# Layer 0's attention: a pair's output product and its addition to the rows, moved by one tick

### What is the reference?

```python
def _L0_xattn_ref(query, key, value, encoding, Wq, bq, Wk, bk, Wv, bv, Wm, bm):
    ...
    q = proj(Wq, bq, query).reshape(b, HD, H, n)
    k = proj(Wk, bk, key).reshape(b, HD, H, n)
    v = proj(Wv, bv, value).reshape(b, HD, H, n)
    ...
    scores = jnp.einsum('bdhn,bdhm->bhnm', q, k) / np.float32(np.sqrt(HD))
    prob = jax.nn.softmax(scores, axis=-1)
    x = jnp.einsum('bhnm,bdhm->bdhn', prob, v)
    out = jnp.einsum('oi,bin->bon', Wm, x.reshape(b, d_model, n)) + bm[None, :, None]
    return out
...
x = x + _L0_xattn_ref(_layernorm(x, axis=-1), ctx_2048, ctx_2048, ...)
```

### What was edited?

TensorE's program issues the output product of a pair at DONE + 15 instead of DONE + 14, and VectorE's program adds it to the rows at DONE + 15 instead of DONE + 14. GpSimd's division stays at DONE + 13.

```diff
@@ TensorE
-                    if (q := a.pair_at(g, DONE + 14)) is not None:
+                    if (q := a.pair_at(g, DONE + 15)) is not None:
                         m_free()
                         pe.wait_ge(a.on_ready, q + 1)
                         nc.tensor.matmul(a.m_ps[:, :], wm[:, :], a.on[:, :, :].rearrange("p b n -> p (b n)"),
                                          start=True, stop=True).then_inc(a.out_done, 1)
```

### What does the profiler show before the change?

One profiled execution on the slowest core, in us unless ns is written; L12 is line 12 of the kernel. 1 busy time (PEld: TensorE's weight loads), 2 busy tenths in 40 slices (PEclk: granted clock), 3 DMA queues, 4 the chain that ended last, 5 costly groups with the idle time before them and its releaser, 6 DMA issues. The chain is left out here.

```text
span 2900.0 us, 46072 instructions
## 1 busy us (share of the span) xinstructions
PE 2294.4 (79%) x14565; PEld 1674.1 (58%) x14574; DVE 1834.8 (63%) x3772; ACT 1523.9 (53%) x3393; POOL 1504.3 (52%) x1491
## 2 busy tenths in 40 slices
PE   4888243967888467499549999976999995999998
PEld 2333021536645333288337777765888884788886
DVE  4777385646435345255558888865888875666565
ACT  0667283652120046344258888865888874344443
POOL 5542103520000244177148888864888882788883
PEclk9999665897999779789769999987999997899999
DMA  5232102533040324233120000011000000233333
GB/s 133 62 88 68 53 0 61 147 122 123 4 180 0 73 59 97 65 91 94 54 79 1 0 0 0 0 38 48 5 5 5 4 1 19 89 112 113 114 114 87
DMA packets 120310, 174.61 MB, mean 60 GB/s; under 512 B 25693, under 2 KB 79869, under 8 KB 117071
## 3 DMA queue, kind: packets, MB, share of 16 engines
q1 hardware_dynamic: 119567, 171.97, 20.6%
q10 hardware_dynamic: 576, 0.52, 0.1%
HBM read 122.45 MB, written 11.48 MB: 46 GB/s over the span
## 5 line engine op out<-in xcount | busy, mean ns | idle before, releaser
L483 DVE TENSOR_REDUCE a_mraw<-a_first_ps 128x4 f32<-128x1024 f32 (+1 forms) x256 | 310.4, 1221 | 149.3 <-PE a_first_ps L334 148.7
L391 ACT ACTIVATE a_et<-a_second_ps 128x1024 f32<-128x1024 f32 x256 | 262.4, 1025 | 160.8 <-PE a_second_ps L352 158.6
L2868 POOL TENSOR_SCALAR a3o_raw<-a3o_raw,a3o_mu,a3o_dev 128x128 f32<-128x128 f32 x320 | 305.4, 968 | 4.8 <-issue 4.8
L2868 POOL TENSOR_SCALAR a3x_raw<-a3x_raw,a3x_mu,a3x_dev 128x128 f32<-128x128 f32 x320 | 284.5, 903 | 4.8 <-issue 4.8
L1696 DVE TENSOR_TENSOR f3e_hidden_low<-f3e_hidden,f3e_hidden_high 128x512 fp32r<-128x512 f32 x96 | 116.9, 1218 | 125.4 <-ACT f3e_hidden_high L1649 125.0
L1560 POOL TENSOR_TENSOR f3e_product<-f3e_silu,f3e_up 128x512 f32<-128x512 f32 x96 | 143.7, 1500 | 72.5 <-PE f3e_u_ps L1576 45.5
L369 PE MATMUL a_o_ps<-a_et,a_vt 128*32 128x256 f32 x2048 | 167.7, 400 | 7.4 <-ACT a_osb L421 6.1
L352 PE MATMUL a_second_ps<-a_qs,a_ks 64*128 64x256 bf16 (+2 forms) x896 | 118.3, 299 | 63.5 <-ACT a_et L391 55.1
L334 PE MATMUL a_first_ps<-a_ks,a_qs 64*128 64x256 bf16 (+2 forms) x1280 | 123.2, 267 | 19.4 <-DMA a_ks<-a_parts 10.3
L352 PEld LDWEIGHTS a_second_ps<-a_qs,a_ks 64*128 64x128 bf16 (+1 forms) x896 | 42.1, 96 | 163.6 <-ACT a_et L391 128.7
L1642 ACT ACTIVATE f3e_silu<-f3e_g_ps 128x512 f32<-128x512 f32 x96 | 57.5, 598 | 144.1 <-PE f3e_g_ps L1576 137.0
(11 more groups left out here) (550 smaller groups left out, 6860.9 us busy)
## 6 DMA issues: line engine op xcount, KB each, us to landing
f_w<-in_f_w SPq DMA_DIRECT2D x16, 1216.0 KB, 8.3
a_qs<-a_parts SPq DMA_DIRECT2D x144, 128.0 KB, 2.4
f_raw<-in_f_w SPq DMA_DIRECT2D x60, 256.0 KB, 3.2
a_ks<-a_parts SPq DMA_DIRECT2D x96, 128.0 KB, 2.4
f3e_spread<-f3e_shares SPq DMA_DIRECT2D x64, 192.0 KB, 3.0
f2e_spread<-f2e_shares SPq DMA_DIRECT2D x36, 256.0 KB, 3.3
f3e_spread<-f3e_shares SPq DMA_DIRECT2D x64, 128.0 KB, 3.2
f_raw<-in_f_w SPq DMA_DIRECT2D x60, 128.0 KB, 3.4
```

Source lines behind the costliest of these rows:

```text
L391: self.nc.scalar.activation(self.et[:, g % self.WAVES_HELD, :, :], self.second_ps[:, :, :], ACT.Exp, scale=self.scale).then_inc(self.e_rea ...
L483: v.tensor_reduce(out, self.first_ps[:, g % 2, :, :].rearrange("p u (c n) -> p u c n", n=N), AX.X, ALU.max).then_inc(self.max_taken, 1)
L2868: mm = nc.gpsimd.tensor_scalar(head, head, mu[:, h:h + 1], dev[:, h:h + 1], ALU.subtract, ALU.mult)
```

### What were the times without the change?

| what | value |
|---|---|
| median of three runs | 2902.39 us |
| the profiled execution's own time | 2901.81 us |
| its span in the profile | 2900.0 us |
| PE busy in the span | 2294.4 us (79%) |
| mean granted TensorE clock | 0.896 |

### What was predicted before the run?

The prediction took the stage as bound by a loop from TensorE's second scores to ScalarE's exponential and back, tick 1.51 us. Gains of 6.0 + 1.4 = 7.4 us from 2902.39 gave 2895.0 us, range 2891.5 to 2899.0.

### Did it help?

Run time stayed within half a per cent, down by 0.45%.

The kernel after takes 2890.01 us (median of five runs, 2887.11 to 2892.21), against 2902.39 us before (2901.69 to 2903.9, five runs). The ratio is 0.9955, with a 95% interval from 0.9945 to 0.9966: faster by about 12.4 us, where 7.4 were forecast.

What follows compares the result with a forecast made beforehand.

Steps and rivals of the forecast that it cites:

- shorter wait for the division, 4 x 1.51: At four of the eight output products, TensorE waits about 0.64 us in place of 2.15: 6.0 us less in all.
- lower clock behind the waits: Behind the stall TensorE ran slower; a shorter stall might give back some 0.4 us each time, 1.4 us for all.
- one more tick of waves goes ahead of the product: In TensorE's order, one more second, first and apply precede the product, reached one tick (1.51 us) later; division not moved.
- nothing is added: Product and addition stay as they are, so no cost is set against the gains of 6.0 + 1.4 = 7.4 us.
- the loop to ScalarE: The stage's bound: from TensorE's second scores to ScalarE's exponential and back, setting a tick of 1.51 us.
- TensorE's wait for the division is the whole loss: TensorE stands 2.15 us for GpSimd's division at four of eight outputs, 8.6 us in all, holding up the next second scores.
- for the last four pairs a tick holds nothing: At the four later outputs the waves run out, and a tick more or less holds nothing.
- the last pair's outputs end the stage at the same distance behind their transfers: At the stage's end, the last pair's outputs keep their distance behind their transfers; nothing is added there.
- the shared PSUM bank, held nearer to the turn of the maxima: Strongest opposing case: product holds the bank one tick nearer that turn; if it slips, four pairs lose a tick each, 2908.4 us.

### Why the direction was right and the size was not

The main cause of the measured outcome: the output product left a tick in which TensorE stood 2.15 us for GpSimd's division, at four pairs, and went to the next tick, where it stands 0.64 us and where ScalarE has 0.82 us of copies more than the tick of 1.51 us holds. Wait and copies now pass at the same time. The period, from one pair's division to the next, fell from 31.57 to 29.22 us at full clock.

Where the stage's gain comes from, in us:

| term | forecast | shown |
|---|---|---|
| shorter wait for the division, 4 x 1.51 | 6.0 | 6.0 (8.6 to 2.6) |
| ScalarE's copies beside the product, 4 x 0.84 (what 1.51 leaves of the period's 2.35) | none | 3.4 |
| lower clock behind the waits | 1.4 | 1.5 |
| a DMA wait in the fourth period | none | 0.2 |
| the stage's tail | none | 1.2 |
| sum | 7.4 | 12.3 |

The two main terms stand apart and add up. From 29.22 us with a wait of 0.64, the kernel with only the copy moved (wait 2.14 us) should have a period of 29.22 + 1.50 = 30.72 us, and has 30.71; the kernel with only the division moved (wait 0.96 us, copies as before) should have 29.22 + 0.32 + 0.84 = 30.38, and has 30.37. VectorE's addition to the rows moved along with the product and was not moved alone; these sums leave nothing for it.

The median fell by 12.4 us. In the two profiled executions the stage ends 13.19 us earlier; 0.86 of that was there before the first product, in the same instructions: from 79.5 to 85.5 us the granted clock was 0.72 before and 1.00 after. The two programs do not differ up to there, and in the experiments' executions it was 0.72, 0.72 and 0.53, so this is put down to the execution and not to the change. The shown terms come from one execution of each kernel, and the times of the kernel after spread over 5.1 us, so that 12.3 meets 12.4 so closely is in part chance.

- **That one more tick of waves goes ahead of the product and the wait falls from 2.15 to 0.64 us: right**, to the hundredth. The division was not moved, so the wait could only lose the tick that TensorE arrives later.
- **That the shorter wait avoids the lower clock, for some 1.4 us: right in all, not in its parts.** After, the granted clock is 1.00 behind all four products; before, it was 0.62, 0.53 and 0.68 behind three. Some 0.4 us was forecast for each of the four; what came of it was 0.27, 1.15 and 0.10 us at three.
- **That nothing is added and the sum is 6.0 + 1.4 us: this step failed.** The sum put ScalarE's part at nothing without a reason; it was 3.4 us. The forecast followed TensorE through its wait and took it that the loop to ScalarE would close as before on the other side. But ScalarE also works in order: before, its bf16 copy and its output copy stood behind the exponential that the wait held up, and came out as a second long tick (exponential to exponential 2.33 us, where 1.51 is the tick). The rows to see it were in the trace before: an idle time of 2.85 us and then four operations of ScalarE without any. With the copy alone put ahead of the exponential, and TensorE's wait still 2.14 us, the period at full clock went from 31.57 to 30.71 us: 0.86 us that are ScalarE's. The median of that kernel, 2898.05 against 2901.26 us beside it, agrees but does not prove it (ratio 0.9984 to 1.0005). The Trainium skill's page "TensorE: Matmul & The Clock Gate" (Part 1) states that ScalarE takes its queue strictly first in, first out; the trace agrees, for before the copy started at 139.55 us, at the end of the exponential, though the rows that it reads were complete at 135.80, and with the copy put ahead it started 0.03 us after its rows (135.97 after 135.94).
- **That TensorE's wait for the division is the whole loss: only in part.** With the division put earlier and the product left where it was, the wait for the division was gone, and yet the period was 30.37 us, against 29.22 for the product one tick later. At its old place the product still stood 0.96 us, in the tick in which ScalarE's copy of the values out of the shared PSUM bank comes, and ScalarE's two other copies were still a tick behind it. That the bank's copy ends this wait is read from the program and from its end, 0.20 to 0.21 us ahead of all four products; no run took it away.
- **That for the last four pairs a tick holds nothing: wrong by 1.2 us.** The product of pair 6 stood one place ahead of the last product with the values (1.12 us of TensorE), on the path to the last output copy and so to the last pair's way through DRAM. With only the last four pairs' products moved, last exponential to last output copy took 2.22 us, as in the kernel after, against 3.41 before. That the last pair's outputs end the stage at the same distance behind their transfers held (15.82 and 15.94 us from that copy), but the copy itself came earlier.
- **That the shared PSUM bank, held nearer to the turn of the maxima, could cost a tick: it did not.** The period after is 29.22 us three times, without any sign of it.

### What carries over to other kernels?

When a blocked instruction is moved in a software pipeline, look not only at its own wait but at what the other in-order engines do in the tick that it leaves and in the tick that it enters: a wait is cheapest in the tick that another engine already makes long. Count a pipeline's gain by its period, between one instruction and its next occurrence, at equal clock, and look at the drain by itself, where one small product can stand ahead of the last of the long chain. A saving of 3 us in 2900 is below what the medians resolve here, but a period in the trace shows it to a few hundredths.

### What did the runs show of the hardware that was not expected?

TensorE's clock can fall behind an idle time of 2.1 us, and does not always. In the kernel before and in two experiments that keep the wait, TensorE stood 2.13 to 2.15 us at twelve products, and behind eight of them the granted clock in the 3.4 us from the product on was 0.50 to 0.68 (1.00 is 2.4 GHz, 0.50 is 1.2 GHz); behind the other four it was 1.00. Where it stood 0.64 or 0.96 us it was 1.00 behind all eight. The Trainium skill's page "TensorE: Matmul & The Clock Gate" (Part 1) says that the clock follows how busy TensorE has recently been, and that the lower level is the default; the direction agrees with these rows.

Such a fall can cost little: in the kernel before, with 0.62, 0.53 and 0.68 granted in these 3.4 us, the three cost 0.27, 1.15 and 0.10 us of the period. A likely reason is that a good part of TensorE's slower work lies beside ScalarE's exponentials and copies; no run tried it. And such falls come and go between executions, in a part of the program that was not changed too (0.86 us of the difference of the two profiled executions).
